# A two-pass expert stage that begins with forty tiles filled by six of eight batches

## The chip, the cores and the metric

One core of a Trainium2 chip. Its engines run their own instruction streams in program order and meet through semaphores: TensorE (PE), VectorE (DVE), ScalarE (ACT), GpSimd (POOL) and SyncE (SP), which here only issues DMAs. The metric is the device time of one execution in microseconds, as the median of several runs.

## The reference

Input x is 8 batches of 1024 rows of 128 floats; adj is a 1024 x 1024 matrix of zeros and ones.

```python
x = x + _L0_gnn_ref(_layernorm(x, axis=-1), adj, ...)   # attention
x = x + _L0_ffn_ref(_layernorm(x, axis=-1), ...)        # experts
```

The attention part has 4 heads of 32. Scores are clipped to +-10, set to -10 where adj is 0, and the softmax is taken within each chunk of 128 keys; the 8 chunks' results are summed, projected by Wo, added to the normalised input and normalised again.

The expert part takes for each of the 8192 rows the two best of 8 gate logits, weighs them by a softmax over the two, and adds for both experts weight * (gelu(row @ W1[e] + b1[e]) @ W2[e] + b2[e]), with a hidden width of 512.

## The kernel before

Attention runs batch after batch (B = 8), each in 16 units (half of the queries x one of 8 key chunks). In unit s TensorE makes the scores of unit s, the context and denominators of unit s-2 and transposes unit s-7; VectorE clips (two clips per unit) and scales, ScalarE takes exponentials, GpSimd sums the chunks. One "piece" per unit (table `PIECES`) carries the projections of the next batch and the output steps of the batches before: `cT` and `wo` (sum transposed, projected), `yT` and `gate` of batch b-1, `rank` of batch b-2. The order is written out by hand in `body(b, par)` of each engine, and a `finish()` for the last two batches.

Each row goes to two experts. The lower numbered one belongs to the first pass, the higher one to the second. `ranks` counts by matmul where each row stands among the rows of its expert; `slots` turns that into places; `entries` writes weights and row numbers beside the row in `xy`; `list_entries` scatters 128 rows by an indirect DMA on GpSimd into `sorted_scratch0` or `sorted_scratch1` (16 such DMAs per batch, 8 for each pass). The tables `LISTING`, `LATE_LISTING` and `LAST_LISTING` say in which unit which of them are issued.

When all batches are listed, VectorE makes two lists for the TP = 70 tiles of 128 rows of each pass: `expert_of` (which expert) and `list_tile` (where the tile lies). The last tile of each expert is filled up with blank rows by DMA (`blank_rows`). Then the experts run over NT = 140 tiles. For tile n SyncE loads the rows into one of RG = 12 buffers; TensorE transposes them (`turn_x`), multiplies by W1 (`up`) and, after ScalarE's gelu, by W2 (`down`); VectorE copies the expert's W1 and b1 beside (`take_w1`), takes the transposed rows (`take_x`), and in `mix` adds b2, multiplies by the row's weight and adds the row; GpSimd scatters the result (`scatter`), in the first pass into `mid_scratch` in the order of the second pass, in the second pass into the output. Pass two reads `mid_scratch`, so its first mix waits for the last scatter of pass one. The expert loop of TensorE is

```python
            for n in range(NT):
                if n + 1 < NT:
                    up(n + 1)
                    later = expert_at(n + 1)
                if n + 2 < NT:
                    turn_x(n + 2)
                down(n, e)
```

W1 and W2 are loaded into the buffer `probs` of the attention stage once it is free (after the last denominators).

## Time and profile before

| | us |
|---|---|
| runs | 945.0, 941.04, 940.42 (median 941.04) |
| profiled execution, its own time | 944.76 |
| its span, first to last instruction | 942.9 |
| TensorE busy in the span | 839.1 (89%) |
| VectorE | 733.6 (78%) |
| ScalarE | 625.2 (66%) |
| GpSimd | 597.8 (63%) |

Terms of the prediction are taken from the profiled execution and set against its own time. "Busy" counts instructions of an engine, without waits, register loads and the issuing of DMAs. TensorE's clock has two levels, 2.4 GHz (1.00 in the rows) and 1.2 GHz (0.50).

### The profile page before, as it was taken

The numbers are of one execution on the slowest core, as the hardware profiler recorded it, in microseconds if no ns is written. First come the engines' busy times: TensorE is split into PE (matmuls) and PEld (weight loads), VectorE is DVE, ScalarE is ACT, GpSimd is POOL, SyncE is SP. The second block draws the span as 40 slices with busy tenths as digits, with TensorE's granted clock in tenths as the row PEclk, the third lists the DMA queues.
The fourth block names the chain that finished last, engine by engine and source line by source line (L and its number), as shares of the span: only waits on it lengthen the run. The fifth ranks groups of instructions, "written<-read, shape, count | busy, mean of one in ns | idle before, by whom it ended". The sixth has DMA issues, their size and how long they took to land. (4 is left out here: it accounts for less than half of the span.)

```text
span 942.9 us, 22512 instructions
## 1 busy us (share of the span) xinstructions
PE 839.1 (89%) x6292; PEld 560.2 (59%) x6292; DVE 733.6 (78%) x1971; ACT 625.2 (66%) x1274; POOL 597.8 (63%) x599
## 2 busy tenths in 40 slices
PE   4499999999999999999999998530999999899996
PEld 1244455544545444544544534320999999899996
DVE  4878989889889889889888888655667776566674
ACT  4397888788788688788788668200665655456653
POOL 4415457478778778778778668667455554465554
PEclk9699999999999999999999999855999999999998
DMA  9664224234334233334323302614553332333340
GB/s 283 148 150 100 63 71 103 66 83 110 99 86 106 84 96 94 104 90 108 95 71 97 104 24 86 191 51 136 130 137 108 107 106 65 104 106 109 98 115 21
DMA packets 93670, 96.79 MB, mean 103 GB/s; under 512 B 18637, under 2 KB 69077, under 8 KB 93552
## 3 DMA queue, kind: packets, MB, share of 16 engines
q1 hardware_dynamic: 81568, 70.36, 29.8%
q0 software_dynamic: 10112, 22.18, 7.2%
q10 hardware_dynamic: 1872, 2.82, 0.9%
q8 instruction: 56, 0.92, 0.4%
q14 instruction: 62, 0.51, 0.2%
HBM read 40.63 MB, written 25.85 MB: 71 GB/s over the span
## 5 line engine op out<-in xcount | busy, mean ns | idle before, releaser
L681 DVE SCALAR_TENSOR_TENSOR probs<-ps_s,cap 128x1024 f32<-128x1024 f32 x256 | 304.8, 1211 | 28.8 <-PE ps_s L424 26.0
L538 ACT ACTIVATE probs<-probs 128x1024 f32<-128x1024 f32 x256 | 260.9, 1053 | 21.1 <-DVE probs L681 20.6
L1312 ACT ACTIVATE hidT<-ps_h,b_now 128x128 f32<-128x128 f32 x560 | 159.7, 368 | 111.6 <-PE ps_h L1272 80.7
L1038 POOL TENSOR_TENSOR ctx_n<-ctx_n,prod 128x512 f32<-128x512 f32 x112 | 145.1, 1296 | 72.3 <-DVE prod L703 71.5
L424 PE MATMUL ps_s<-q_stack,k_stack 128*128 128x512 f32 x512 | 158.7, 431 | 14.7 <-DMA k_stack<-ctx_n 9.3
L1272 PE MATMUL ps_h<-xT,w_now 128*128 128x128 f32 x1120 | 150.6, 278 | 3.7 <-DVE xT L1330 3.7
L1282 PE MATMUL ps_y<-probs,hidT 128*128 x1120 | 150.1, 277 | 0.1
L1272 PEld LDWEIGHTS ps_h<-xT,w_now 128*128 128x128 f32 x1120 | 138.6, 195 | 4.0 <-DVE xT L1330 3.9
L544 ACT ACTIVATE ctx_sb<-ps_c 128x512 f32<-128x512 f32 x128 | 75.7, 591 | 98.0 <-PE ps_c L434 97.5
L434 PE MATMUL ps_c<-probs,v_sb 128*32 128x512 f32 x1024 | 138.1, 612 | 0.0
L1282 PEld LDWEIGHTS ps_y<-probs,hidT 128*128 128x128 f32 x1120 | 137.3, 193 | 1.2 <-issue 0.8
L443 PE MATMUL ps_d<-probs,place 128*32 128x512 f32 x1024 | 134.4, 597 | 0.0
L1247 POOL DMA_INDIRECT out<-rows x70 | 75.7, 1081 | 62.6 <-issue 35.0
L1319 DVE COPY w_now<-probs 128x512 f32 x140 | 62.5, 447 | 67.0 <-issue 65.5
L1247 POOL DMA_INDIRECT mid_scratch<-rows x70 | 69.5, 993 | 67.0 <-DVE rows L1343 57.9
L424 PEld LDWEIGHTS ps_s<-q_stack,k_stack 128*128 128x128 f32 x512 | 88.5, 192 | 38.6 <-issue 18.4
L461 PEld LDWEIGHTS ps_t<-ident,ctx_sb 128*128 128x128 f32 x492 | 53.0, 140 | 87.5 <-ACT ctx_sb L544 45.7
L703 DVE TENSOR_TENSOR prod<-ps_t,recip 128x512 f32<-128x512 f32 x107 | 72.8, 680 | 16.1 <-issue 14.1
L443 PEld LDWEIGHTS ps_d<-probs,place 128*32 128x32 f32 x1024 | 33.5, 111 | 78.1 <-issue 75.3
L461 PE MATMUL ps_t<-ident,ctx_sb 128*128 128x128 f32 x492 | 79.4, 284 | 0.0
L1151 POOL DMA_INDIRECT sorted_scratch<-xy,slot x64 | 64.3, 1004 | 18.0 <-issue 16.6
L1151 POOL DMA_INDIRECT sorted_scratch<-xy,slot_sb x64 | 64.2, 1003 | 16.5 <-issue 14.8
(169 smaller groups left out, 1041.8 us busy)
## 6 DMA issues: line engine op xcount, KB each, us to landing
q_stack<-part SPq DMA_DIRECT2D x256, 64.0 KB
k_stack<-part SPq DMA_DIRECT2D x224, 64.0 KB, 2.0
rows<-sorted_scratch SPq DMA_DIRECT2D x70, 129.0 KB, 2.1
rows<-sorted_scratch SPq DMA_DIRECT2D x70, 65.0 KB, 2.4
rows<-mid_scratch SPq DMA_DIRECT2D x70, 64.0 KB, 2.0
x_res<-x_dram SPq DMA_DIRECT2D x8, 512.0 KB
x_in<-x_dram SPq DMA_DIRECT2D x7, 512.0 KB, 4.3
probs<-adjT_dram ACTq DMA_DIRECT2D x4, 512.0 KB, 7.9
```

The lines of the kernel that those rows point to most:

```text
L424: last = pe.matmul(ps_s[hp][:, n, :], k_stack[par][:, h, j * P:(j + 1) * P], q_stack[par][:, h, half * NQ:(half + 1) * NQ], start=True, st ...
L434: last = pe.matmul(ps_c[DH * h:DH * (h + 1), :], v_sb[par][:, j, DH * h:DH * (h + 1)], probs[:, u % RING, h, :], start=True, stop=True, ti ...
L443: last = pe.matmul(ps_d[DH * h:DH * (h + 1), :], place[:, g_, :], probs[:, u % RING, h, :], start=(g_ == 0), stop=(g_ == GROUP - 1), tile_ ...
L461: last = pe.transpose(bank[:, t * P:(t + 1) * P], ctx_sb[:, u % CRING, t * P:(t + 1) * P], ident[:, :])
L538: act.activation(buf, buf, ACT.Exp).then_inc(probs_ready, 1)
L681: dve.scalar_tensor_tensor(out=probs[:, u % RING, 2 * hp:2 * hp + 2, :], in0=ps_s[hp][:, :, :], scalar=-CLIP, in1=c, op0=ALU.max, op1=ALU. ...
L1038: pool.tensor_tensor(dst, dst, prod[:, u % 2, :, :], ALU.add).then_inc(summed, 1)
L1151: return pool.indirect_dma_start(out=sorted_dram[k][:, :], out_offset=bass.IndirectOffsetOnAxis(ap=slot[:, t, k:k + 1], axis=0), in_=rows[ ...
L1247: pool.indirect_dma_start(out=dst[:, :], out_offset=bass.IndirectOffsetOnAxis(ap=place[k][:, r, :], axis=0), in_=x2[:, r, :], in_offset=No ...
L1272: last = pe.matmul(ps_h[n % 2][m // 2][:, m % 2 * P:m % 2 * P + P], w1_now[:, n % 2, m * P:(m + 1) * P], xT[:, n % 2, :], start=True, stop ...
L1282: last = pe.matmul(ps_y[n % 2][:, 0:D], hidT[:, n % 2, m, :], w2[:, bass.ds(e, 1), m, :], start=(m == 0), stop=(m == HB - 1))
L1312: act.activation(hidT[:, n % 2, m, :], ps_h[n % 2][m // 2][:, m % 2 * P:m % 2 * P + P], ACT.Gelu, bias=b1_now[:, n % 4, m:m + 1]).then_inc ...
```

## The change

A tile that holds only rows of batches 0 to 5 does not need the last two batches. `SAFE` = 40 is the number of such first-pass tiles that six batches fill whatever the gate chooses. Their list (`safe_table`) is made by VectorE in eight parts in units 9 to 15 of batch 7 and just after. W1 and W2 get buffers of their own, laid over `q_stack0` and `k_stack0`, and are loaded during batch 7; the expert stage's small buffers lie in `probs`, and its PSUM banks are those of attention. TensorE, ScalarE and VectorE run tiles 0, 1, 2 between the last steps of attention and go on with tile 3 behind the ranks of batch 7. The remaining lists (`rest_table`: 30 tiles of the first pass, 70 of the second) are made in steps in front of tiles 4 to 34. Listings of the last two batches are issued between the scatters of tiles 2 to 40, blank rows between the row loads of tiles 15 to 38. In the second pass the mix stands three tiles behind (`BEHIND`), over a ring of four `y` buffers. In attention, `entries` moves from unit 6 to behind the second clip of unit 7 (not in batch 7), and listings end one unit earlier. A few small VectorE steps are merged, and the gate of batch 6 stands ahead of a transpose.

```diff
+SAFE = ((B - 2) * N - EX * (P - 1) + P - 1) // P - 1
+REST = TP - SAFE
+TAIL_TILES = 4
+BLANK_AT = 15
+Y_RING, BEHIND = 4, 3
...
-LISTING = {7: (0,), 8: (1, 2), 9: (3, 4), 10: (5, 6), 14: (7,), 15: (8, 9)}
-LATE_LISTING = {0: (10, 11), 1: (12, 13), 2: (14, 15)}
+LISTING = {8: (0, 1, 2), 9: (3, 4), 10: (5, 6), 12: (7,), 14: (8,), 15: (9, 10)}
+LATE_LISTING = {0: (11, 12), 1: (13, 14, 15)}
...
+                for dst, name in weights["table"]:
+                    sp.dma_start(dst, a[name]).then_inc(table_in, 16)
+                for dst, name in weights["input"]:
+                    sp.dma_start(dst, a[name]).then_inc(w_in, 16)
+                sp.wait_ge(scores_ready, SLOTS * (B - 1))
+                for dst, name in weights["stacks"]:
+                    sp.dma_start(dst, a[name]).then_inc(w_in, 16)
...
-            sp.wait_ge(fill_ready, 1)
-            for e in range(0, EX, 2):
-                first = sp.value_load(fill_i[0:1, 0, e:e + 1], min_val=0, max_val=EX * CAP - P)
-                blank_rows(sp, a, first_rows, first, 1, first_blank)
...
+                pe.wait_ge(scaled, UNITS * b + 13)
+                begin()
+                pe.wait_ge(wo_taken, 2 * b + 1)
+                piece("cT", 1, b, par)
+                piece("wo", 1, b, par)
+                tile(0)
+                pe.wait_ge(wo_taken, 2 * b + 2)
+                ranks(b - 1)
+                tile(1)
+                pe.wait_ge(rank_taken, b)
+                piece("yT", 0, b, par)
+                pe.wait_ge(yT_taken, 2 * b + 1)
+                piece("yT", 1, b, par)
+                piece("gate", 0, b, par)
+                tile(2)
                 pe.wait_ge(gate_taken, B + 1)
                 ranks(b)
+                for n in range(3, NT):
+                    tile(n)
...
-                        if s == 6:
+                        if s == (6 if b == B - 1 else 7):
                             entries(b - 2, par)
+                    if b == B - 1 and s >= 9:
+                        safe_table(s - 9)
...
+                elif part == 4:
+                    step(dve.tensor_tensor(safe_gone, first_ends.unsqueeze(1).to_broadcast([P, SAFE, EX]),
+                                           now.unsqueeze(2).to_broadcast([P, SAFE, EX]), ALU.is_le))
...
+                    dve.scalar_tensor_tensor(out=list_tile[:, 0:SAFE], in0=safe_expert, scalar=float(CAP // P),
+                                             in1=safe_start, op0=ALU.mult, op1=ALU.add).then_inc(safe_ready, 1)
...
+            def rest_table(n):
+
+                if n == 4:
+                    step(dve.tensor_tensor(tiles[:, :, :], fill[:, :, :], slot0, ALU.subtract))
+                    step(dve.tensor_scalar(tiles[:, :, :], tiles[:, :, :], P / 2 - 0.5, 1.0 / P, ALU.add, ALU.mult))
...
+                elif n in (7, 24):
+                    k = int(n == 24)
+                    step(dve.tensor_tensor(gone[k], ends[:, k, :].unsqueeze(1).to_broadcast([P, counts[k], EX]),
+                                           tile_no[:, 0:counts[k]].unsqueeze(2).to_broadcast([P, counts[k], EX]),
+                                           ALU.is_le))
+                elif n in (9, 26):
+                    k = int(n == 26)
+                    step(dve.tensor_tensor(gone_tiles[k], gone[k],
...
+                take_w1(1)
+                rescale(14)
+                rescale(15)
+                take_x(0)
+                take_x(1)
                 dve.wait_ge(wo_taken, 2 * b + 1)
                 last_stats("g", 0)
-                take("rank", 0, B - 2, 1 - par)
-                rescale(14)
-                rescale(15)
-                slots(B - 2, 1 - par)
-                entries(B - 2, 1 - par)
+                choose(b - 1)
                 last_norm("g", 0, 1)
-                last_stats("y", 0)
                 take("wo", 1, b, par)
                 dve.wait_ge(wo_taken, 2 * b + 2)
                 last_stats("g", 1)
-                last_norm("y", 0, 2)
-                last_norm("g", 1, 3)
+                last_stats("y", 0)
+                tile(0)
+                last_norm("g", 1, 2)
+                take("rank", 0, b - 1, 1 - par)
                 last_stats("y", 1)
+                tile(1)
+                last_norm("y", 0, 3)
                 last_norm("y", 1, 4)
+                tile(2)
+                slots(b - 1, 1 - par)
+                entries(b - 1, 1 - par)
+                take("gate", 0, b, par)
+                find_top(b)
+                find_gap(b)
+                choose(b)
+                tile(3)
+                take_ranks(b)
+                slots(b, par)
+                dve.wait_ge(slots_ready, B)
+                dve.wait_ge(rank_taken, B)
+                dve.tensor_copy(fill_i[:, :, :], fill[:, :, :]).then_inc(fill_ready, 1)
+                entries(b, par)
+                for n in range(4, NT):
+                    rest_table(n)
+                    tile(n)
...
+                scatter(0)
+                scatter(1)
+                for n in range(0, 2 * T, 2):
+                    list_entries(b - 1, 1 - par, n)
+                for n in range(2, NT):
+                    scatter(n)
+                    if n < 2 + T:
+                        list_entries(b, par, 2 * (n - 2))
+                    elif n < 2 + 5 * T and n % 2 == 0:
+                        of, t = divmod((n - 2 - T) // 2, T)
+                        list_entries(b - 1 + of, (1 - par, par)[of], 2 * t + 1)
...
+    ps_x = [ps_s[1][:, i, :] for i in range(2)]
+    ps_h = [[ps_c[:, :], ps_d[:, :]], [ps_s[0][:, i, :] for i in range(2)]]
+
+    def y_bank(n):
+        return 1 if n >= TAIL_TILES and n % 2 else 0
+
+    ps_y = (ps_t[:, :], ps_free[:, :])
...
+        sp.wait_ge(safe_ready, 1)
+        for n in range(TP):
+            if n == SAFE:
+                sp.wait_ge(late_listed[0], 16 * 2 * T)
+                sp.wait_ge(first_blank, 16 * EX)
+                sp.wait_ge(table_ready, 1)
+            load_rows(n, tile_at(n))
+            if n == BLANK_AT:
+                sp.wait_ge(fill_ready, 1)
+            of, e = divmod(n - BLANK_AT, EX)
+            if 0 <= of < 3:
+                dst, done = ((first_rows[0], first_blank), (second_rows[0], blank), (second_rows[1], blank))[of]
+                first = sp.value_load(shared["fill_i"][0:1, min(of, 1), e:e + 1], min_val=0, max_val=EX * CAP - P)
+                blank_rows(sp, a, [dst], first, 1, done)
+        sp.wait_ge(late_listed[1], 16 * 2 * T)
+        sp.wait_ge(blank, 16 * 2 * EX)
+        sp.wait_ge(table_ready, 2)
...
+        def tile(n):
+            if n + 1 < NT:
+                expert[n + 1] = expert_at(n + 1)
+            down(n, expert.pop(n))
+            if n + 2 < NT:
+                up(n + 2)
+            if n + 3 < NT:
+                turn_x(n + 3)
...
+        def tile(n):
+            if n + 2 < NT:
+                take_w1(n + 2)
+            if n >= 1:
+                take_y(n - 1)
+                if n <= TP:
+                    mix(n - 1)
+                elif n > TP + BEHIND:
+                    mix(n - 1 - BEHIND)
+            if n + 2 < NT:
+                take_x(n + 2)
+            if n == NT - 1:
+                take_y(n)
+                for m in range(n - BEHIND, NT):
+                    mix(m)
...
+        w_up = ctx.enter_context(nc.sbuf_tensor("w_up", [P, EX, HID], F32))
+        w_down = ctx.enter_context(nc.sbuf_tensor("w_down", [P, EX, HB, D], F32))
...
```

How TensorE's order changes at the end of attention. Before, from the last transposes of contexts (`ctx_sb`) on: the sum of batch 7 (`ctx_n`), its projection (`w_o`), two transposes of normed rows (`xy`), the gate (`w_g`), the ranks (`hot`, nine matmuls, the last seven left out), and then the experts.

```order
L461 MATMUL ps_s<-ident,ctx_sb 128x128 x8
L382 MATMUL ps_x<-ident,ctx_n 128x128 x4
L387 MATMUL ps_x<-w_o,ynT 128x128 x4
L393 MATMUL ps_x<-ident,xy 128x128 x8
L398 MATMUL ps_x<-w_g,ynT 128x8 x8
L406 MATMUL ps_x<-hot,earlier 128x144
L408 MATMUL ps_x<-hot,every 128x128
```

Of the changed kernel, from the same transposes on. Everything of an expert tile now bears the name `probs`, in which its buffers lie: L1367 is `turn_x`, L1375 `up`, L1394 the load of an expert's number.

```order
L463 MATMUL ps_s<-ident,ctx_sb 128x128 x8
L1367 MATMUL ps_s<-ident,probs 128x128 x2
L1375 MATMUL ps_c<-probs 128x128 x2
L1375 MATMUL ps_d<-probs 128x128 x2
L1394 TENSOR_LOAD full
L1394 ISA x2
L1375 MATMUL ps_s<-probs 128x128 x4
L1367 MATMUL ps_s<-ident,probs 128x128
L384 MATMUL ps_x<-ident,ctx_n 128x128 x4
L389 MATMUL ps_x<-w_o,ynT 128x128 x4
```

Three transposes of rows and two up-projections now stand between the last context and the sum of batch 7; tiles 0, 1 and 2 follow in the same manner behind the projection, the ranks of batch 6 and the gate.

How VectorE's order changes at the lists. Before, they stand in one piece behind the counts (`fill`); `full` is where the finished lists lie, the other names are borrowed attention buffers.

```order
L954 CAST fill_i<-fill 128x16
L957 TENSOR_TENSOR v_sb<-fill,full 128x16
L958 TENSOR_SCALAR v_sb<-v_sb 128x16
L959 TENSOR_SCALAR v_sb<-v_sb 128x16
L962 TENSOR_TENSOR xnT<-full,v_sb 128x64 x2
L965 TENSOR_REDUCE v_sb<-xnT 128x16
L968 TENSOR_TENSOR xn<-v_sb,full 128x560
L968 TENSOR_TENSOR xnT<-v_sb,full 128x560
```

Of the changed kernel, the first step of the lists (L972, L973) and tile 4 behind it: number and copy of W1 and b1 (L1438 to L1445), y and mix of tile 3 (L1459, L1468), x (L1452), and then the next step.

```order
L972 TENSOR_TENSOR v_sb<-fill,full 128x16
L973 TENSOR_SCALAR v_sb<-v_sb 128x16
L1438 TENSOR_LOAD full
L1438 ISA x2
L1441 ISA
L1441 COPY probs<-w_up 128x512
L1445 ISA
L1445 COPY probs<-full 128x4
L1459 ISA
L1459 TENSOR_TENSOR probs<-ps_t,x_in 128x128
L1468 SCALAR_TENSOR_TENSOR probs<-probs 128x128
L1452 COPY probs<-ps_s 128x128
```

The steps of the lists have moved from one block ahead of the experts to single steps, each with a whole tile behind it.

## Rows read from the trace of the kernel before

**Rows 1.** Busy time of each engine by window, then clock, DMA share, GB/s

```profile
core 0: us, PE busy (x) PEld busy (x) DVE busy (x) ACT busy (x) POOL busy (x), PEclk, DMA share, GB/s
600.00:620.00 20.00, 6.79 (x44) 5.37 (x42) 15.98 (x65) 1.07 (x3) 9.80 (x10) 0.67 0.59 189
620.00:640.00 20.00, 5.43 (x29) 4.89 (x29) 11.05 (x68) 1.14 (x3) 14.74 (x16) 0.50 0.18 61
640.00:660.00 20.00, 0.67 (x2) 0.41 (x3) 9.04 (x22) 0.00 (x0) 14.68 (x15) 0.50 0.53 150
660.00:680.00 20.00, 20.00 (x158) 19.60 (x158) 12.00 (x44) 12.26 (x41) 9.18 (x10) 0.88 0.53 132
```

**Rows 2.** Timeline of TensorE, 590 to 660 us (start, us, what, [idle before])

```profile
602.84 1.07 PE L461 MATMUL ps_s<-ident,ctx_sb 128*128 128x128 f32 x8
...
637.25 0.28 PE L406 MATMUL ps_x<-hot,earlier 128*128 128x144 bf16 x1 [3.61 <-DVE hot L778]
...
658.12 0.45 PE L1264 MATMUL ps_xT<-ident,rows 128*128 128x128 f32 x1 [20.10 <-DMA rows<-sorted_scratch]
```

**Rows 3.** Timeline of VectorE, 596 to 652 us

```profile
633.68 0.23 DVE L752 TENSOR_TENSOR logit<-ps_x,b_g 128x64 f32<-128x64 f32 x1 [5.54 <-PE ps_x L398]
...
639.73 0.17 DVE L957 TENSOR_TENSOR v_sb<-fill,full 128x16 f32<-128x16 f32 x1
...
647.91 0.30 DVE L985 TENSOR_TENSOR full<-xn 128x140 int32<-128x140 f32 x1
```

**Rows 4.** Timeline of GpSimd, 600 to 665 us

```profile
616.73 1.04 POOL L1151 DMA_INDIRECT sorted_scratch<-xy,slot_sb  x1 [0.34 <-issue]
...
662.02 0.97 POOL L1151 DMA_INDIRECT sorted_scratch<-xy,slot  x1 [0.30 <-issue]
```

**Rows 5.** The chain that ended last, first pass (start, us, what)

```profile
672.03 0.89 PE ps_y L1282 x8
...
761.52 0.89 PE ps_y L1282 x8
```

**Rows 6.** Timeline, one expert tile of the first pass on VectorE

```profile
794.71 0.43 DVE L1319 COPY w_now<-probs 128x512 f32 x1 [0.46 <-issue]
...
795.12 0.28 DVE L1338 TENSOR_TENSOR y<-ps_y,x_in 128x128 f32<-128x128 f32 x1
...
795.85 0.29 DVE L1330 COPY xT<-ps_xT 128x128 f32<-128x128 f32 x1
...
796.62 0.43 DVE L1319 COPY w_now<-probs 128x512 f32 x1 [0.47 <-issue]
```

**Rows 7.** Timeline of all engines where the passes meet, 790 to 812 us

```profile
798.50 0.97 POOL L1247 DMA_INDIRECT mid_scratch<-rows  x1 [0.94 <-DVE rows L1343]
...
803.63 0.35 DVE L1343 SCALAR_TENSOR_TENSOR rows<-y,rows 128x128 f32<-128x128 f32 x1 [4.40 <-DMA rows<-mid_scratch]
...
804.24 1.77 PE L1272 MATMUL ps_h<-xT,w_now 128*128 128x128 f32 x8 [3.74 <-DVE xT L1330]
...
809.76 1.06 PE L1272 MATMUL ps_h<-xT,w_now 128*128 128x128 f32 x8
```

**Rows 8.** Timeline of all engines, the last scatter

```profile
936.81 0.97 POOL L1247 DMA_INDIRECT out<-rows  x1 [0.30 <-issue]
```

**Rows 9.** Timeline of SyncE's DMA queue, 654 to 705 us

```profile
655.31 14.54 SPq L1214 DMA_DIRECT2D rows<-sorted_scratch  x13
...
673.17 0.34 SPq L1214 DMA_DIRECT2D rows<-sorted_scratch  x1
...
676.29 0.34 SPq L1214 DMA_DIRECT2D rows<-sorted_scratch  x1
```

**Rows 10.** Waits of TensorE and VectorE, 200 to 590 us (us, times, longest)

```profile
PE ps_x L406 <- DVE xy L746: 3.5, 4, 1.8
...
DVE xy L746 <- DMA sorted_scratch<-xy,slot: 2.7, 2, 2.1
```

**Rows 11.** Page, costliest groups (busy, mean ns, idle before): scatters of the first pass

```profile
L1247 POOL DMA_INDIRECT mid_scratch<-rows x70 | 69.5, 993 | 67.0 <-DVE rows L1343 57.9
```

636 lines of the change are left out of this document (313 added, 323 removed).

## The prediction

> **What bounds the kernel now.** I read the busy time by window first, since it shows which stages have a limit of their own. From 600 to 660 us TensorE works 6.79, 5.43 and 0.67 of 20 us, and its granted clock falls to 0.50; from 660 us it is full [rows 1]. So the program is two stages that TensorE fills and about 56 us between them that it does not. The timeline of TensorE says where the gap lies: its last dense work of attention ends at 603.91 (602.84 + 1.07), the ranks of batch 7 stand at 637.25, and the first expert transpose at 658.12, after 20.10 us in which it waits for its rows [rows 2]. The gap has two halves. Up to 637 us runs the chain of the last two batches: sum, projection, two norms, gate, top two, ranks. From 638 to 658 us run the expert lists on VectorE, 639.73 to 648.21 [rows 3], the last listings on GpSimd, 32 of them from 616.73 to 662.99, the last ones back to back with 0.30 us between [rows 4], the blank rows and the first row loads.
>
> In the expert stage TensorE is the limit. From 672.03 (tile 4's down-projection) to 761.52 lie 47 tiles, 1.90 us each [rows 5]. VectorE is close behind: from one tile's copy of W1 to the next it takes 1.91 us, 0.47 of it the gap before the copy in which it loads the expert's number [rows 6]. Two smaller losses stand in this stage: where the passes meet TensorE sits idle 3.74 us [rows 7], and the last scatter follows the one before by 0.97 + 0.30 = 1.27 us [rows 8].
>
> **The change part by part.** The sum is made against the profiled execution's own 944.76 us (span 942.9); three runs gave 945.0, 941.04 and 940.42, so it is one of the upper ones.
>
> *Start of the experts, 27.5 us gained.* The second half of the gap leaves the path: tiles 0 to 39 need only what six batches listed, so TensorE can go on with tile 3 right after the ranks of batch 7. The first half stays, and it gets longer, as tiles 0 to 2 are put between its steps. How much is decided by VectorE, which now has the chain and the tiles. In 600 to 640 us it is busy 15.98 + 11.05 = 27.0 us [rows 1], some 2.8 of them after the ranks, so 24.2 busy and 12.9 idle up to 637.1. Added before the ranks are W1 and b1 of tiles 0 to 4 (0.47 + 0.41 each, up to y's start at 795.12), x of the five (0.29), and y with its mix of tiles 0 and 1 (0.73, up to x's start) [rows 6]: 5 x 1.17 + 2 x 0.73 = 7.3 us. The idle part shrinks, for a norm's root on GpSimd and a transpose now have a tile or the older batch's entries to cover them; the wait for the gate, 5.54 us [rows 3], stays in most part, as TensorE is still at half clock there. With 8 us idle left (bounds 4 and 12.9) the ranks of batch 7 come at 600 + 24.2 + 7.3 + 8 = 639.5, against 637.25. TensorE is no tighter: 12.2 us busy in 600 to 640 plus five up-projections and three down-projections at half clock, 1.77 us each [rows 7], and six transposes of 0.45 [rows 2], together 17 us, fits into 40.
>
> Behind the ranks VectorE takes them, makes slots, counts and entries, the first step of the lists, and tile 3's y before tile 4 may write the same bank: about 5 us, so tile 4's down-projection starts near 644.5. Before it started at 672.03 [rows 5]. Gain 27.5, bounds 22 and 31. The rows for it come early: SyncE waits for the last listing of batch 5, and then needs 1.12 us per load (14.54 over 13) [rows 9], while TensorE has until about 603 before it asks for the first.
>
> *Clock.* Before, the half-clock phase of the experts was over before 672.03. After, tile 4 and perhaps 5 and 6 still run at half clock, 1.9 us more each; the mean of 0.88 in 660 to 680 [rows 1] shows that it passes soon. Cost 1.5 (0 to 4).
>
> *The lists, spread over tiles 4 to 34.* They cost 8.48 us in one piece (639.73 to 648.21) [rows 3]; the first list shrinks from 70 to 30 tiles, a few small steps are added: 7.5. VectorE is not hidden here: its 1.91 us per tile stand against 1.90 [rows 5, 6]. What hides part of it is the wait for x's transpose: y and mix (0.28 [rows 6], 0.35 [rows 7]) leave 0.1 of the 0.73 up to x, some 3 us over 31 tiles. So 4.5 lost (0 to 7.5).
>
> *Where the passes meet.* A mix of the second pass comes three tiles later. From the last scatter at 798.50 to the first mix of the second pass at 803.63 pass 5.13 us [rows 7]; three tiles are 5.7 us, so the wait is covered. What it cost: 3.74 idle, and 804.24 to 809.76 for two tiles that take 3.81 at full clock, 1.71: 5.4 gained (bounds 0 and 5.4).
>
> *The end.* The same lag leaves four mixes behind the last tile, and four scatters where one stood: three more at 1.27 [rows 8], 3.8 lost. Nothing hides them.
>
> *Attention.* The late listing ends one unit earlier. Batch b's projection was written only after those rows had left, and TensorE waited 3.5 us in all behind it, VectorE 2.7 us and a similar amount for the other buffer [rows 10]: 2.5 gained (0 to 3.5; GpSimd is denser then). In units 9 to 15 of batch 7 VectorE gets the first forty tiles' list, about 3.7 us (half of 8.48, one list of 40 for two of 70); it has idle time there, so 1.5 lost (0 to 3.7). W1 and W2 load during batch 7, into the space of a stack that is free; nobody waits for them.
>
> *Listings and blank rows beside tiles, 0.* GpSimd issues one scatter and one listing per tile for tiles 2 to 9, 2.54 us at 1.27 each [rows 4], against 1.90: 5.1 us late at tile 10. Then three instructions per two tiles, 1.91: level until tile 41. SyncE takes 3.12 us for a row with two blank tiles, (673.17 to 676.29) and 1.12 for a row [rows 9], so 2.12 with one: over 24 tiles 5.3 us late. Twelve row buffers less the three tiles that a transpose runs ahead leave 9 x 1.90 = 17.1, less about 6 from mix to landed row: 11. Both delays together, 10.4, just fit.
>
> The mean scatter of the first pass takes 993 ns [rows 11], while VectorE copies a W1 of 0.43 us in each tile [rows 6]. The Trainium skill's page SBUF — State Buffer, section "SBUF: two separate sides", says that a VectorE instruction in a two-port mode holds the port pair it shares with GpSimd for its whole length, and GpSimd stands meanwhile. By that rule each GpSimd instruction could wait out one such copy; this trace shows 0.02 us of it over the 0.97 of a plain issue.
>
> Sum: 27.5 - 1.5 - 4.5 + 5.4 - 3.8 + 2.5 - 1.5 = 24.1 us. From 944.76 this is 920.7, from the median 916.9; I take the middle, rounded up, 919.
>
> **The rivals.**
> 1. *GpSimd falls behind, some of the gain is given back.* If its 64 instructions behind tiles 2 to 41 take 1.27 + 0.2 each, 13 us come on top of a slack that is all but used up: about 931. For it speaks that the slack is 0.6 us; against it the 993 ns [rows 11]. Chance 0.12.
> 2. *Slower than before.* The same mechanism with a price above which it decides: 24.1 us lost over 64 instructions is 0.38 each, so from 1.65 us per instruction on. Waiting out a 0.43 us copy every time would do it: 64 x 0.43 = 27.5, some 945. The 993 ns speak against it: 0.04. The Trainium skill's rule on the shared port pair would at its worst make just this of it.
> 3. *The change does not do all it says.* TensorE runs its program in order, and a tile between two steps of the chain waits for VectorE. If tiles 0 to 2 only push the chain back, start and chain add: the ranks at 645, tile 4 at 650, 5 us less: 925 to 928. Chance 0.12.
> 4. *More than forecast.* If the added matmuls keep the clock from falling, the gate, transposes and tiles in the chain take half, some 5 us, and if the lists hide, 4.5 more: 909 to 912. The clock fell in the gap because TensorE had nothing, and it still has gaps of some us. Chance 0.12.
>
> **The numbers.** My forecast, the experts start early and all seven terms near their values, 913 to 924, has 0.60. The range that holds 8 in 10 takes in rivals 3 and 4 and the nearer part of 1: 908 to 930. About 0.5% (4.7 us) is what a measurement of this kernel can tell from no change. Faster by more takes in the forecast, rivals 1, 3 and 4, 0.95; within it 0.02; slower 0.03, most of rival 2.
>
> **What would show it.** Right: TensorE's windows from 605 to 645 with tiles between the steps of the chain (lines 384, 389, 395 and 400 of the changed kernel); ranks of batch 7 near 639.5; tile 4 near 644.5; a mean distance of tiles 5 to 35 near 2.05 us against 1.90 after; no idle TensorE where the passes meet; four scatters of 1.27 at the end. The forecast is wrong if TensorE waits for rows of tiles 16 to 40 (rival 1), if the ranks stand later than 642 (rival 3), or if the clock is above 0.5 in the chain (rival 4).

## The result

The changed kernel takes 921.26 us, the median of four runs (920.9 to 922.63), against 941.14 of the kernel before in the same session: ratio 0.9774, 95% interval 0.9753 to 0.9795. Forecast were 919 (908 to 930) and "faster" with 0.95. The profiled execution has a span of 919.7 us, against 942.9. That is 23.2 us between the two profiled executions, where the medians are 19.9 apart: the profiled execution of the kernel before, 944.76, lies 3.6 above its median, and no run tells in which stage these 3.6 lie. The stages below are those of the two profiles.

### The profile page after: what moved, and what is told of

It is laid out like the page before. It is cut to its first block, busy times and chain, and to the rows that moved or that the text cites. A ratio compares the mean times of both kernels' runs of the same rounds, so it can differ in the third digit from the quotient of the medians.

```text
span 919.7 us, 22609 instructions
## 1 busy us (share of the span) xinstructions
PE 841.4 (91%) x6292; PEld 563.0 (61%) x6292; DVE 732.1 (80%) x1968; ACT 628.6 (68%) x1276; POOL 595.1 (65%) x599
## 4 chain that ended last, share of the span: by engine, by line
PE 75%; DVE 11%; issue 5%; POOL 4%; ACT 1%; DMA 1%; DVEq 1%; POOLq 0%; ACTq 0%
PE ps_c L436 11%; PE ps_s L426 10%; PE ps_d L445 9%; PE ps_s L1375 7%; PE ps_t L1387 7%; PE ps_x L1387 6%; PE ps_t L463 6%; PE ps_c L1375 4%; DVE probs L700 4%; PE ps_d L1375 3%; PE ps_x L375 3%; PE ps_t L454 2%; PE ps_s L1367 2%; DVE prod L722 1%; PE ps_x L400 1%
## 5 line engine op out<-in xcount | busy, mean ns | idle before, releaser
L1425 ACT ACTIVATE probs<-ps_s,probs 128x128 f32<-128x128 f32 x280 | 80.1, 368 | 60.9 <-PE ps_s L1375 49.4
L1441 DVE COPY probs<-w_up 128x512 f32 x140 | 62.9, 449 | 68.8 <-issue 57.8
L1351 POOL DMA_INDIRECT out<-probs x70 | 68.7, 981 | 66.6 <-DVE probs L1468 59.2
L426 PEld LDWEIGHTS ps_s<-q_stack,k_stack 128*128 128x128 f32 x512 | 88.6, 192 | 36.7 <-issue 16.3
L1351 POOL DMA_INDIRECT mid_scratch<-probs x70 | 72.8, 1040 | 37.0 <-issue 26.9
L1425 ACT ACTIVATE probs<-ps_c,probs 128x128 f32<-128x128 f32 x140 | 43.9, 364 | 67.4 <-PE ps_c L1375 54.9
L1387 PE MATMUL ps_t<-w_down,probs 128*128 x576 | 78.7, 281 | 5.8 <-DVE probs L1459 3.7
L1375 PE MATMUL ps_s<-probs 128*128 128x128 f32 x560 | 76.6, 281 | 1.3 <-DVE probs L1452 1.2
L1387 PEld LDWEIGHTS ps_t<-w_down,probs 128*128 128x128 f32 x576 | 72.0, 197 | 6.2 <-issue 6.2
```

Source lines behind the costliest of these rows:

```text
L426: last = pe.matmul(ps_s[hp][:, n, :], k_stack[par][:, h, j * P:(j + 1) * P], q_stack[par][:, h, half * NQ:(half + 1) * NQ], start=True, st ...
L1351: pool.indirect_dma_start(out=dst[:, :], out_offset=bass.IndirectOffsetOnAxis(ap=place[k][:, r, :], axis=0), in_=x2[:, r, :], in_offset=No ...
L1375: last = pe.matmul(ps_h[n % 2][m // 2][:, m % 2 * P:m % 2 * P + P], w1_now[:, n % 2, m * P:(m + 1) * P], xT[:, n % 2, :], start=True, stop ...
L1387: last = pe.matmul(ps_y[y_bank(n)][:, 0:D], hidT[:, n % 2, m, :], w2[:, bass.ds(e, 1), m, :], start=(m == 0), stop=(m == HB - 1))
L1425: act.activation(hidT[:, n % 2, m, :], ps_h[n % 2][m // 2][:, m % 2 * P:m % 2 * P + P], ACT.Gelu, bias=b1_now[:, n % 4, m:m + 1]).then_inc ...
```

## The profile after

The first view to read is again the busy time by window. This is the changed kernel, over the stretch of [rows 1]; the columns are the same:

```profile
600.00:620.00 20.00, 9.42 (x55) 8.67 (x55) 17.65 (x84) 5.31 (x14) 7.66 (x7) 0.70 0.18 48
620.00:640.00 20.00, 16.05 (x93) 15.07 (x94) 13.54 (x85) 7.62 (x17) 12.03 (x12) 0.71 0.24 78
640.00:660.00 20.00, 18.52 (x154) 17.34 (x152) 13.28 (x52) 10.29 (x36) 14.41 (x15) 1.00 0.55 152
660.00:680.00 20.00, 19.61 (x170) 19.24 (x171) 14.31 (x56) 11.41 (x40) 15.43 (x16) 1.00 0.57 138
```

TensorE works 16.05 us of 620 to 640, where it had 5.43, and 18.52 of 640 to 660, where it had 0.67. Its granted clock is 0.71 in 620 to 640, where it was 0.50, and full from 640. TensorE's timeline shows the tiles between the steps of the chain; the lines answer to [rows 2] and to the start of [rows 5] (L1387 is a down-projection, L408 the ranks, L400 the gate):

```profile
609.06 1.06 PE L1387 MATMUL ps_t<-w_down,probs 128*128 x8
...
620.31 2.07 PE L1387 MATMUL ps_t<-w_down,probs 128*128 x8 [3.52 <-DVE probs L1459]
...
627.15 2.51 PE L400 MATMUL ps_x<-w_g,ynT 128*128 128x8 f32 x16 [0.69 <-ACT ynT L591]
629.51 2.05 PE L1387 MATMUL ps_t<-w_down,probs 128*128 x8
...
633.28 0.33 PE L408 MATMUL ps_x<-hot,earlier 128*128 128x144 bf16 x1
...
634.31 1.56 PE L1387 MATMUL ps_t<-w_down,probs 128*128 x8 [0.22 <-DVE probs L1459]
...
638.92 1.15 PE L1387 MATMUL ps_t<-w_down,probs 128*128 x8 [2.05 <-ACT probs L1425]
```

The next two lines are the stretch from the end of attention (the last denominators) to the ranks of batch 7, first before, then after; the third number of busy time is VectorE's:

```profile
595.75:637.25 41.50, 14.44 (x86) 12.16 (x86) 27.29 (x138) 3.40 (x7) 25.92 (x24) 0.63 0.44 132
592.56:633.28 40.72, 26.27 (x155) 24.17 (x156) 31.96 (x150) 9.79 (x25) 18.89 (x18) 0.73 0.22 63
```

Tile 4's down-projection starts at 638.92, 33.1 us earlier than at 672.03 in [rows 5]. Its wait of 2.05 us also shows how a releaser can mislead. The profile puts it down to ScalarE, which at that moment ended the gelu of tile 5. Tile 4's own gelu had ended by 633.94. What TensorE waited for was VectorE's taking of y of tile 3 from the same bank, 638.39 to 638.67, behind a step of the lists, as VectorE's timeline shows (L972, L973: the list step; L1441: W1; L1459: y):

```profile
636.75 0.17 DVE L972 TENSOR_TENSOR v_sb<-fill,full 128x16 f32<-128x16 f32 x1
636.95 0.25 DVE L973 TENSOR_SCALAR v_sb<-v_sb 128x16 f32<-128x16 f32 x1
637.98 0.43 DVE L1441 COPY probs<-w_up 128x512 f32 x1 [0.77 <-DVE v_sb L973]
638.32 0.17 DVE L1445 COPY probs<-full 128x4 f32 x1
638.39 0.28 DVE L1459 TENSOR_TENSOR probs<-ps_t,x_in 128x128 f32<-128x128 f32 x1
```

Where the passes meet, the timelines of all engines show the same steps as [rows 7], with no idle time ahead of the first mix of the second pass (L1468, 779.25):

```profile
773.31 0.99 POOL L1351 DMA_INDIRECT mid_scratch<-probs  x1 [1.25 <-DVE probs L1468]
...
776.50 6.89 SPq L1314 DMA_DIRECT2D probs<-mid_scratch  x12
...
779.25 0.34 DVE L1468 SCALAR_TENSOR_TENSOR probs<-probs 128x128 f32<-128x128 f32 x1
```

The end is longer. GpSimd's timeline has the four extra scatters in a row; the last answers to [rows 8]:

```profile
903.46 0.97 POOL L1351 DMA_INDIRECT out<-probs  x1 [0.82 <-DVE probs L1468]
904.74 0.97 POOL L1351 DMA_INDIRECT out<-probs  x1 [0.30 <-DVE probs L1468]
906.02 0.97 POOL L1351 DMA_INDIRECT out<-probs  x1 [0.30 <-issue]
907.30 0.97 POOL L1351 DMA_INDIRECT out<-probs  x1 [0.30 <-issue]
908.57 0.97 POOL L1351 DMA_INDIRECT out<-probs  x1 [0.31 <-issue]
```

Behind them stands an instruction that the busy time does not count: GpSimd's closing drain, which the view of a source line lists (duration ns min/median/max, start). It is this in the changed kernel:

```profile
L1496 POOLq DRAIN  x1: 8156/8156/8156, 911.3 to 911.3; - x1
```

and this in the kernel before:

```profile
L1373 POOLq DRAIN  x1: 3174/3174/3174, 939.5 to 939.5; - x1
```

No DMA packet moves in the changed kernel after 910.4 us; the drain lasts from 911.3 to 919.5.

For the comparisons below every kernel is cut at the same marks (each kernel is named by its experiment, told further down): the end of the last denominators (end of attention), VectorE's start on y of tiles 4, 35, 69, 74 and 139, and the end of the span. Each row is read from the timelines of one profiled execution, in us:

| kernel | attention ends | y 4 | y 35 | y 69 | y 74 | y 139 | drain | span |
|---|---|---|---|---|---|---|---|---|
| before | 595.75 | 673.30 | 732.37 | 797.04 | 812.23 | 935.23 | 3.17 | 942.9 |
| changed | 592.56 | 641.00 | 706.97 | 771.77 | 780.93 | 903.33 | 8.16 | 919.7 |
| changed_again | 592.29 | 640.57 | 706.83 | 772.07 | 781.70 | 904.22 | 8.16 | 920.6 |
| no_lag | 594.74 | 643.56 | 709.80 | 774.66 | 790.87 | 913.35 | 8.16 | 926.1 |
| catch_up | 592.66 | 642.29 | 708.45 | 773.29 | 782.45 | 904.73 | 8.16 | 917.5 |
| steps_behind | 594.13 | 642.26 | 707.64 | 773.83 | 783.05 | 905.39 | 8.16 | 921.7 |
| blanks_apart | 592.21 | 640.39 | 704.50 | 769.33 | 778.49 | 900.77 | 8.16 | 917.1 |
| steps_lazy | 594.81 | 643.06 | 705.28 | 770.16 | 779.32 | 901.60 | 8.16 | 917.9 |
| old_listing | 600.22 | 649.90 | 716.13 | 780.98 | 790.14 | 912.64 | 8.16 | 929.0 |
| together | 594.91 | 643.49 | 705.92 | 770.83 | 779.99 | 902.39 | 8.16 | 915.1 |
| op_midway | 591.50 | 639.89 | 706.03 | 770.89 | 780.04 | 902.49 | 8.16 | 915.2 |
| lists_first | 596.07 | 645.74 | 736.05 | 802.17 | 811.38 | 933.72 | 3.01 | 944.9 |
| lists_by_four | 591.78 | 639.35 | 701.77 | 767.29 | 776.45 | 898.89 | 8.48 | 912.0 |
| listing_alone | 593.54 | 670.85 | 730.50 | 795.12 | 811.65 | 934.53 | 3.17 | 942.2 |

From the first two rows, gains of the changed kernel by stage: attention 3.19; from there to tile 4 77.55 - 48.44 = 29.11; tiles 4 to 35 59.07 - 65.97 = -6.90; 35 to 69 -0.13; 69 to 74, where the passes meet, 15.19 - 9.16 = 6.03; 74 to 139 0.60; from there to the end 7.7 - 16.4 = -8.7. The sum is 23.2, the difference of the spans. No run undoes the early start itself; that it earned the 29.11 is read from these stages and the timelines.

## The experiments

Each ratio is against runs of the kernel before on the same chip. The eleven profiles with one and the same attention part (all but before, old_listing and listing_alone) have it end between 591.5 and 596.1, so the stages are compared by their own length and not by the total. Where a gain is a few us, the intervals of the total often overlap, and the gain is shown by the stage of one profile alone.

**no_lag.** Only the lag of the mixes is undone.

```diff
-Y_RING, BEHIND = 4, 3
+Y_RING, BEHIND = 4, 0
```

> The mixes of the second pass again follow their own tile (lag 0 instead of 3); all else as in the changed kernel, which took 921.3 us. Two things are undone at once, and they show at two places of the trace. Where the passes meet, the first mix waits for the middle rows again: the theory expects PE idle there about 3.7 us and tiles 69 to 73 later by about 5.4 us in all; the rival, that the earlier second list has taken this stall away, expects none. At the end: from the end of the last matmul to the end of the span the changed kernel takes 16.5 us, the kernel before 7.9. Of that GpSimd's closing drain is 8.16 us against 3.17. Theory: the drain grows with the scatters that are issued one right behind the other (five after, two before), so with lag 0 the drain is 3.2 again and the end 7.9: 8.6 us back. Rival: the drain belongs to the longer program and stays at 8.2, so that only the three scatters of 1.28 come back: the end is 12.7. Sum: by the theory 921.3 + 5.4 - 8.6 = 918; with the drain as it is 921.3 + 5.4 - 3.8 = 923.

Measured: 926.44 us, ratio 0.9811 (0.9787 to 0.9835). The stall is back. The first mix of the second pass waits for its middle rows, on VectorE and then on TensorE, as their two timelines show:

```profile
781.80 0.35 DVE L1468 SCALAR_TENSOR_TENSOR probs<-probs 128x128 f32<-128x128 f32 x1 [5.19 <-DMA probs<-mid_scratch]
...
782.41 2.08 PE L1375 MATMUL ps_s<-probs 128*128 128x128 f32 x8 [4.59 <-DVE probs L1452]
```

Tiles 69 to 74 take 16.21 us against 9.16: the lag earns 7.05 there. From y of tile 139 to the end it is 12.8 against 16.4, so its price is 3.6, three scatters. The drain is 8.16 as before: my theory that the scatters in a row make it long is refuted, and the rival stands. The lag earns 3.4 us net.

**catch_up.** The lag is worked off before the end.

```diff
-                elif n > TP + BEHIND:
-                    mix(n - 1 - BEHIND)
+                else:
+                    for m in range(n - 1 - lag(n - 1), n - lag(n)):
+                        mix(m)
...
+        def lag(n):
+            return max(0, min(BEHIND, n - TP, (NT - 2 - n) // 3))
```

> The lag of three mixes is kept where the passes meet and is worked off before the end: in tiles 130, 133 and 136 of 140 two mixes stand instead of one, so that the last tiles are as in the kernel before. GpSimd has 1.90 us for each tile and needs 1.28 for a scatter, so three tiles are enough for one more scatter. Theory (the drain grows with the scatters in a row): the end from the last matmul to the end of the span falls from 16.5 to 7.9 us, the time from 921.3 to about 913. Rival (the drain belongs to the program): it falls by the three scatters alone, 3.8, to 917.5. A second rival: VectorE, which paces the second pass at 1.89 to 1.90, loses 0.35 for each of the three extra mixes and then hands on about 1 us, so 914 or 918.5.

Measured: 922.49 us, 0.9776 (0.9751 to 0.9802), span 917.5. The stretch of no_lag's stall stays at 9.16, tiles 74 to 139 stay at 122.3, and the end takes 12.8: 3.6 us back in this stage, as the first rival had it. The total does not show it: the ratio is that of the changed kernel, and the stretch from attention to tile 4 was 1.2 us longer in this profile. The drain is unmoved.

**op_midway.** catch_up, and a fill on GpSimd ahead of scatter 100.

```diff
+                    if n == 100:
+                        pool.memset(minus_half[:, :], -0.5)
                     scatter(n)
```

> The kernel whose lag is worked off before the end (profiled span 917.5 us), and beside it one small fill of a constant on GpSimd ahead of scatter 100 of 140. GpSimd's closing drain was 3.174 us in the kernel before, behind 167 row DMAs in a row with no other operation of GpSimd between them, and 8.156 us in the changed kernel and in four variants of it, behind 172 in a row; it did not change with how the last scatters were spaced. 4.98 us for 5 DMAs is 0.996 each, the time of one scatter. Theory: the drain works off what is owed by a count of row DMAs since GpSimd's last operation of another kind, and with 40 behind the fill the drain falls, to 0.2 us if only what goes beyond 164 is owed, or to 4.2 us if the count wraps at 16. The time is then 917.5 - 8.0 = 909.5 or 913.5. Rival: the length of the run of row DMAs has nothing to do with it, and drain and time stay at 8.16 and 917.5. The fill itself is worth 0.1 us.

Measured: 918.19 us, 0.9752 (0.972 to 0.9785), span 915.2. The drain is 8.16 once more. What is shorter than in catch_up lies ahead of tile 4 (y 4 at 639.89 against 642.29), which the edit doesn't touch. The theory is refuted.

**lists_first.** GpSimd sends all row DMAs of the last two batches ahead of scatter 2.

```diff
+                for t in range(T):
+                    list_entries(b, par, 2 * t)
+                for of in range(2):
+                    for t in range(T):
+                        list_entries(b - 1 + of, (1 - par, par)[of], 2 * t + 1)
                 for n in range(2, NT):
                     scatter(n)
-                    if n < 2 + T:
-                        list_entries(b, par, 2 * (n - 2))
-                    elif n < 2 + 5 * T and n % 2 == 0:
...
```

> Only GpSimd's order is altered in the changed kernel: the row DMAs of the last two batches all go out ahead of scatter 2, as in the kernel before, where in the changed kernel they stand one or none behind each scatter up to tile 41. Time is lost by it: twenty-four row DMAs of 1.28 us are 31 us ahead of scatter 2, and the ring of twelve rows covers some 20 of it, so tiles 12 to 20 are late by about 10 us and the time is near 930. The run is for GpSimd's closing drain: if the mixed order of row DMAs and scatters makes it 8.16 us, it falls to 3.17 here; if it is the program's otherwise, it stays at 8.16.

Measured: 946.73 us in a single run, span 944.9; one transpose of TensorE waits 15.9 us for its row, as scatter 2 leaves only at 673.38. The drain falls:

```profile
L1496 POOLq DRAIN  x1: 3011/3011/3011, 941.7 to 941.7; - x1
```

So it is GpSimd's order, row DMAs mixed in between the scatters, that makes the closing drain 5 us longer. The loss of time was larger than the 10 us expected: tiles 4 to 35 take 90.3 us, against 66.0 in the changed kernel.

**old_listing.** The row DMAs of the attention units and the entries go back to their old places.

```diff
-LISTING = {8: (0, 1, 2), 9: (3, 4), 10: (5, 6), 12: (7,), 14: (8,), 15: (9, 10)}
-LATE_LISTING = {0: (11, 12), 1: (13, 14, 15)}
+LISTING = {7: (0,), 8: (1, 2), 9: (3, 4), 10: (5, 6), 14: (7,), 15: (8, 9)}
+LATE_LISTING = {0: (10, 11), 1: (12, 13), 2: (14, 15)}
...
-                        if s == (6 if b == B - 1 else 7):
+                        if s == 6:
```

> The row DMAs of the attention units go back to units 7 to 2 and the entries back behind unit 6 in all batches; the expert part stays as changed. The changed kernel ended its attention 3.2 us earlier than the kernel before, where a net of 1.0 had been forecast from 2.5 for the listing. Theory: the whole 3.2 us is due to this part (the wait of about 3.5 us of W_o for the row DMAs of the last batch but two is gone), so the attention ends 3.2 us later and the time is 924.5. Rival: it is due to the shorter choice of experts (two copies and comparisons fewer in each batch) and to the other order of loads; then the attention ends within 0.7 us of where it does, and the time stays at 921 to 922.

Measured: 930.49 us, 0.9849 (0.9822 to 0.9875). The attention ends at 600.22, against 591.5 to 596.1 with the part in place: 4 to 9 us, more than either expectation. The last batch alone takes 73.4 us from denominators to denominators, against 68.3 in the changed kernel and at most 70.3 in the others with the part in place, and VectorE's timeline shows in it the wait that had gone:

```profile
538.34 0.69 DVE L765 TENSOR_TENSOR xy<-ps_x,xn_bo 128x512 f32<-128x512 f32 x1 [3.40 <-DMA sorted_scratch<-xy,slot_sb]
```

**listing_alone.** The same part alone, put into the kernel before (the diff above, reversed).

> The kernel before, with one part of the change alone: the row DMAs of the attention units in units 8 to 1 and the entries behind the second clip of unit 7. With that part undone in the changed kernel the last of its eight batches took 73.4 us instead of 68.4, and a wait of 3.4 us of VectorE for the row DMAs came back. Theory one: the part is worth 2 to 3 us in the kernel before (the waits of W_o for the row DMAs in the middle batches, about 1 us each in two or three of them), and its last batch, 68.2 us before, stays as it is, since it has no tables to make behind unit 9: 938.5. Rival: it is worth 5 to 6 us here as well, 935.5; the last batch would then be at 63.

Measured: 943.69 us in twelve runs, 0.9997 (0.9979 to 1.0015). The profile's attention ends at 593.5, 2.3 us earlier, but the runs allow no more than 2 us of gain and centre on none. So the part is worth little by itself and some 5 us in the changed kernel, whose last batch also makes the first list on VectorE. That the list is what the old stall collides with is argued from the batch in which the 5 us lie; no run took the list out.

**steps_behind.** The list steps stand behind the tile's copies of W1 and b1.

```diff
-                    rest_table(n)
-                    tile(n)
+                    tile(n, rest_table)
...
             if n + 2 < NT:
                 take_w1(n + 2)
+            if between:
+                between(n)
```

> In tiles 4 to 34 the step of the lists stands behind the tile's copy of W1 and b1 instead of ahead of it. Tiles 4 to 35 take 66.5 us in the changed kernel, 7.5 more than at the 1.90 of the other tiles. Theory: the cost is that W1's copy is late, since its register load waits behind the step (the gap before the copy is 0.77 to 0.79 us with a step, 0.32 to 0.48 without), and TensorE waits for x and for h behind it; placed behind the copy, the step delays only the taking of y, of which two banks stand ready. Then 4 to 5 of the 7.5 us come back: about 917. Rival: VectorE has no room in a tile of 1.90 and the step's own busy time (about 0.6 to 1.2 us each) is the cost wherever it stands: 921, within 1 us. A loss is possible if y is then taken too late for its bank: 923.

Measured: 923.76 us, 0.9795 (0.9762 to 0.9828); tiles 4 to 69 take 131.6 against 130.8. The total follows the rival, but not for its reason: up to tile 32 the tiles are 1.7 us faster, and then something else is late. TensorE's timeline at the first of two losses (L1366 is x's transpose, L1386 the down-projection):

```profile
701.33 0.33 PE L1366 MATMUL ps_s<-ident,probs 128*128 128x128 f32 x1 [0.33 <-DMA probs<-sorted_scratch]
702.17 1.15 PE L1386 MATMUL ps_x<-w_down,probs 128*128 x8 [0.52 <-ACT probs L1424]
```

The transpose waits for a row. Along tiles 15 to 38 SyncE sends one row tile and one blank each 2.6 us (24 blanks from 645.60 to 706.41), and the tiles now need them faster. SyncE's timeline around the loss (L1308 loads rows, L1233 sends a blank):

```profile
700.14 0.35 SPq L1308 DMA_DIRECT2D probs<-sorted_scratch  x1
701.37 0.54 SPq L1233 DMA_DIRECT2D mid_scratch<-blank_dram  x1
702.69 0.35 SPq L1308 DMA_DIRECT2D probs<-sorted_scratch  x1
```

**blanks_apart.** As steps_behind, and besides the sixteen blanks of the second half go out in every second tile.

```diff
-            of, e = divmod(n - BLANK_AT, EX)
+            turn = n - BLANK_AT
+            if turn >= EX:
+                turn = EX + (turn - EX) // 2 if turn % 2 else -1
+            of, e = divmod(turn, EX)
```

> The steps of the lists stand behind the copy of W1, as in the run that kept its total (profiled span 921.7 us), and the sixteen blank tiles of the second half go out one in every second tile, 24 to 54, where they went out one in each of tiles 23 to 38. In the earlier run tiles 4 to 32 were 1.7 us faster than in the changed kernel, and TensorE then waited at tiles 33 and 36 for rows of the sorted list (0.33 us for the DMA, about 2 us lost in all): SyncE sent one tile of rows and one blank each 2.5 us. Theory: rows are the second limit, so with fewer blanks the tiles 32 to 38 run at 1.9 and the 1.7 to 2 us stay gained: the stretch from tile 4 to tile 69 falls from 131.6 to about 129.3, and the time to 919. Rival: the loss at tiles 33 and 36 comes from the steps themselves, and the stretch stays at 131.6.

Measured: 920.76 us, 0.9771 (0.9741 to 0.98), span 917.1. Tiles 4 to 69 take 128.9 (129.3 expected): SyncE's rows were the second limit, worth 2.6 us with the steps behind. Against the changed kernel the stretch is 1.8 us shorter; the total, at a ratio of 0.9771, does not tell the two apart.

**steps_lazy.** As blanks_apart, and besides VectorE waits for a step's last instruction only ahead of the next step.

```diff
+            def leave(ins):
+                ins.then_inc(dve_step, 1)
+                unwaited.append(next(steps))
...
+                if unwaited and n in (5, 6, 7, 9, 11, 13, 15, 17, 24, 26, 28, 30, 32, 34):
+                    dve.wait_ge(dve_step, unwaited.pop())
```

> As the run with the blanks in every second tile, and besides VectorE does not wait for the end of a step's last instruction in the same tile but ahead of the next step, one or more tiles later. Theory: what a list step costs beyond its busy time is the wait for its own end, which holds back the instructions behind it (with a step ahead, the register load began only when the step had ended, 0.30 us, and the copy of W1 came 0.77 to 0.79 us behind the step instead of 0.32 to 0.48). Without it 0.3 us come back in each of 15 tiles: the stretch from tile 4 to tile 69 falls by another 3 to 4.5 us, to about 125.5, and the time to 915. Rival: the busy time of the steps is the cost; the stretch falls by less than 1 us.

Measured: 918.5 us, 0.9729 (0.9702 to 0.9755). Tiles 4 to 69 take 127.1, another 1.8 less, between theory (3 to 4.5) and rival (below 1). VectorE's timeline shows the step (L995) between the copies and y, and W1 of the next tile 0.31 us behind x:

```profile
646.62 0.43 DVE L1451 COPY probs<-w_up 128x512 f32 x1 [0.31 <-issue]
646.96 0.16 DVE L1455 COPY probs<-full 128x4 f32 x1
647.03 0.40 DVE L995 TENSOR_TENSOR xn<-v_sb,full 128x240 f32<-128x240 f32 x1
647.38 0.29 DVE L1469 TENSOR_TENSOR probs<-ps_t,x_in 128x128 f32<-128x128 f32 x1
647.78 0.35 DVE L1478 SCALAR_TENSOR_TENSOR probs<-probs 128x128 f32<-128x128 f32 x1
648.05 0.28 DVE L1462 COPY probs<-ps_s 128x128 f32<-128x128 f32 x1
648.64 0.43 DVE L1451 COPY probs<-w_up 128x512 f32 x1 [0.31 <-issue]
```

Of the 6.9 us lost in tiles 4 to 35, 3.7 are thus place, wait and rows; 62.22 against 59.07 leaves 3.2. That these are the steps' own work (7.9 us busy in all) is not shown: no run leaves the work out.

**together.** steps_lazy with catch_up's lag, and an addition on GpSimd ahead of scatter 100 (`pool.tensor_tensor(minus_half, minus_half, minus_half, ALU.add)`) in place of the fill.

> Three things that earned time, in one kernel: the steps of the lists behind the copy of W1 without a wait for their own end, the blanks of the second half in every second tile, and the lag worked off before the end; and one addition of a constant on GpSimd ahead of scatter 100, in place of the fill that did not change the closing drain. Theory for the parts: they stand at different places and add up, 917.9 (profiled span of the steps without a wait) less 3.6 at the end is 914.3, with 1 to 2 us more or less by the attention, which ended between 591.5 and 594.8 in the profiled runs. Rival for the parts: with earlier rows or earlier scatters something else is late in the second pass, and the end comes back less than 2. For the drain: an addition runs through GpSimd's arithmetic as a fill might not; if the drain counts row DMAs since such an operation it falls from 8.16 to 4.2 or less and the time by 4 to 8 more; if not it stays at 8.16.

Measured: 916.92 us, ratio 0.9719 (0.9703 to 0.9736), span 915.1. The parts add up (914.3 expected, with an attention that ended at 594.91; the end takes 12.7 us against 16.3 in steps_lazy), and the drain is 8.16: an operation of another kind among the scatters does not change it.

**lists_by_four.** together, with the row DMAs in groups of four.

```diff
-                    if n < 2 + T:
-                        list_entries(b, par, 2 * (n - 2))
...
+                    if n in (3, 7):
+                        for t in range(n - 3, n + 1):
+                            list_entries(b, par, 2 * t)
+                    elif n in (12, 20, 28, 36):
...
```

> The three parts together as before (profiled span 915.1 us, closing drain 8.16), and GpSimd's row DMAs of the last two batches stand in groups of four behind scatters 3, 7, 12, 20, 28 and 36, where they stood singly behind 24 of the scatters 2 to 40. With all of them ahead of scatter 2 the drain was 3.01, with them singly 8.16, so the order makes it. Theory: the drain grows with the number of times that GpSimd goes over from scatters to row DMAs; with 6 such turns in place of 24 it falls to about 3.0 + 5.15 x 6/24 = 4.3, and the span to 911.3. Rival: any row DMA behind a scatter of the expert part makes it 8.16, and the span stays at 915. Four row DMAs hold a scatter up by 5.1 us; the ring of twelve rows covers that if SyncE's rows have room, else one or two waits of PE for rows appear between tiles 10 and 40, 1 to 3 us.

Measured: 914.62 us, 0.9731 (0.9702 to 0.9759), span 912.0 with an attention that ended at 591.78. The drain is 8.48: six turns cost as much as twenty-four, so the number of turns is not it. The 3.1 us by which the span is shorter than in together are the attention's. By ratio it is no better than together, the best of these kernels: 2.8% under the kernel before, where the changed kernel is 2.1 to 2.3% under it.

**changed_again.** The changed kernel, for its time beside the last ones.

> The changed kernel as it is, for its time on this chip beside the others. If the chip is the only difference, its ratio to the kernel before is 0.977 to 0.978 as measured first, and its span 919 to 922; the stretch from tile 4 to tile 69 is 130.8 and the drain 8.16, since these did not vary among the variants. If the first profile was an unusually short one in its attention, the span is 921 to 922 with the attention ending near 594.5.

Measured: 922.61 us, 0.9788 (0.9769 to 0.9808); tiles 4 to 69 take 131.5, the drain is 8.16.

## Why the prediction was right, and where it wasn't

The time came out 2 us from the forecast, and that is in part luck: the terms were further off than their sum. They missed by +3.1 (start and clock), +2.2 (attention), -2.4 (lists), +1.1 (0.6 where the passes meet, 0.5 in the tiles behind the lists, for which no term stood) and -4.9 us (end), which cancel to -0.9 of the 24.1. Against the medians' 19.9 the sum was 4.2 too high; the forecast of 919 lay between the two counts.

- *Start and clock: 27.5 - 1.5 = 26.0 forecast, 29.1 measured.* The mechanism held: tiles 0 to 2 fit between the steps, and tile 4 followed the ranks by 5.6 us (5 forecast). The mis-sized term is VectorE's idle time ahead of the ranks. From the end of attention to the ranks pass 40.7 us after and 41.5 before, and VectorE is busy 31.96 of them against 27.29, so the work added is 4.7 us. The 7.3 of the forecast hold 5 x 0.47 = 2.35 of gaps for register loads, which busy time leaves out; without them it is 4.95, near the measured 4.7. The idle time, loads included, fell from 14.2 to 8.8; forecast was a fall from 12.9 to 8 and 2.35 on top, which is 2.9 us less of a fall. Up to 2.1 of these 2.9 are the wait for the gate, which is 3.46 (VectorE's L771 at 629.70) where 5.54 was to stay in most part: tile 2 and the entries of batch 6 fill VectorE from 622.70 to 626.24 meanwhile.
- *The clock, as a term and as rival 4.* The term of 1.5 was wrong: tile 4's down-projection takes 1.15 us, full clock, where those of tiles 1 and 2 took 2.07 and 2.05, and the cost of 1.5 did not arise. I had named a clock above 0.5 in the chain as the sign of rival 4, and the sign was there: the granted clock was 1.00 from 607.9 to 614.7, 0.50 to 624.9, 1.00 to 628.3 and 0.50 to 635.1. TensorE was busy 4.5 us in the two full stretches, which at half clock would have taken about as much again (an estimate from 1.06 and 2.07 us for the same eight matmuls at either level); how much of that lay on the path, no run tells.
- *Attention: 2.5 - 1.5 = 1.0 forecast, 3.2 measured.* I added two terms as if they were independent, and the runs speak against it: listing_alone shows about nothing and old_listing 4 to 9 us. How much of the 3.2 in one pair of profiles is the usual scatter of the attention is open.
- *The lists: 4.5 forecast (0 to 7.5), 6.9 measured.* Another 0.8 stands ahead of the mark: from tile 4's down-projection to its y pass 2.08 us after and 1.27 before, with the step of tile 5 between them, so the lists cost 7.7 and the start gained 29.9. The steps' work was sized well, 7.9 us busy for 7.5. The step that failed is the 0.1 us per tile by which the wait for x's transpose was to hide them, 3 us over 31 tiles: as much was lost as the steps are busy. It was reckoned over all 31, and only 15 of them have a step. The steps also put a wait of their own ahead of the register load, and the rows came near their limit. blanks_apart and steps_lazy took 3.7 of it away, so it was the steps' place, their wait and the rows that kept them from hiding, at least in that part.
- *Where the passes meet: 5.4 forecast, 6.0 measured.* The mechanism held, a little above its upper bound of 5.4; no_lag shows 7.05 for the same stall in the changed kernel.
- *The end: 3.8 forecast, 8.7 measured.* The three scatters are 3.6, by no_lag and catch_up. The other 5.0 are GpSimd's closing drain, which I had not looked at, since no busy time counts it. It hangs on GpSimd's new order, which I had put down as costing nothing.
- *Rival 1, GpSimd behind.* Scatters of the first pass take 1040 ns on average, against 993 in [rows 11], so its 0.2 us per instruction did not come, and TensorE has no listed wait for rows from 640 to 710. The slack on rows was as thin as worked out, though: at 1.7 us less per 28 tiles, the rows were late.
- *Rivals 2 and 3* did not occur: the ranks stand at 633.28 and not behind 642.

## What to carry to other kernels

When work that ran alone is dealt out beside a stage, look for two prices beyond its busy time: a wait for its own end that holds back what is queued behind it, and the queue (here SyncE's) that was level before and is now a second limit. Each limit hides the next: the 1.7 us that steps_behind gained over its first tiles were lost again until the rows were freed too. And read what runs between the last transfer and the end of the span: an instruction that the busy time leaves out was the largest single error here.

## What the runs showed of the hardware

GpSimd's closing drain took 3.17 us in the kernel before and in listing_alone, 8.16 in the changed kernel and eight variants that mix row DMAs with the scatters singly, 8.48 with groups of four and 3.01 with all row DMAs ahead of scatter 2. It did not depend on the spacing of the last scatters, on a fill or on an addition among them. What GpSimd does in it stays open.

VectorE's copy of W1, 0.43 us in a tile, took 1.07 and 1.12 at the end of the attention, beside GpSimd's sums. VectorE's and GpSimd's timelines:

```profile
594.49 1.07 DVE L1441 COPY probs<-w_up 128x512 f32 x1 [0.48 <-issue]
...
598.82 1.12 DVE L1441 COPY probs<-w_up 128x512 f32 x1
599.86 1.23 DVE L1445 COPY probs<-full 128x4 f32 x1
```

```profile
594.01 1.27 POOL L1124 TENSOR_TENSOR ctx_n<-ctx_n,prod 128x512 f32<-128x512 f32 x1 [1.16 <-DVE prod L722]
...
598.39 2.67 POOL L1124 TENSOR_TENSOR ctx_n<-ctx_n,prod 128x512 f32<-128x512 f32 x2 [0.81 <-DVE prod L722]
```

GpSimd's first sum ends at 595.28 and the copy that began inside it at 595.56. The Trainium skill's page SBUF — State Buffer, section "SBUF: two separate sides", says that a VectorE instruction in a two-port mode and an instruction of GpSimd lock each other out of the port pair they share, and that whichever starts first keeps it for its whole length; here the trace agrees, with VectorE as the one that waits, 0.6 to 0.7 us per W1 copy and 1.1 on the small copy of b1, which ends at 601.09, 0.02 us behind the second sum of the last line.
